# One core, four batches in turns: the MLP's leftover tile as full-array matmuls, and a new turn order

## Chip, core and metric

One core of a Trainium2 chip runs the whole program once. The metric is the device time of one execution in microseconds (us); the lowest spread the three runs of the kernel before show is 2063.88 to 2066.52 us.

## What is computed

Four independent sequences (batches) of 1024 tokens, width 256. First a recurrent attention block with a layer norm before and after, then two transformer layers with windowed attention and a gated MLP, then a layer norm and a residual. All of it in fp32. The change touches the MLP, which stands in each of the two layers:

```python
HID = int(DIM * 4 * 2 / 3)          # 682
h = (h - mu) / jnp.sqrt(var + 1e-05) * lg + lb
h = h @ w1 + b1                     # 256 -> 2 * 682
a, g = jnp.split(h, 2, axis=-1)
h = a * jax.nn.gelu(g, approximate=False)
x = x + h @ w2 + b2                 # 682 -> 256
```

682 hidden units are five tiles of 128 and a leftover of 42 (`HT` = 6 tiles, `HLAST` = 42).

## The kernel before

**Tiling.** A batch is walked in eight chunks of 128 tokens, in order, since the first block carries a state from chunk to chunk. Each batch (0 to 3, in the tables A, B, C, D) has its own tiles in SBUF and its own two PSUM banks (`psum0` to `psum3`, 1024 columns each, `BANK` = 512 the second one's first column). Weights are loaded once and stay.

**Turns.** Each engine runs four threads, one for each batch. A thread is a generator: `stage(s, l, u)` issues the instructions of stage `s` of layer `l` for batch `u` and gives up the engine at each `yield`. What lies between two yields is a turn here. The tables `PERIOD` and `BEGIN` say in which order an engine takes its turns: a letter is the batch that goes next. A period is one chunk's worth of turns of all four batches: on TensorE (PE) 4 x 53 = 212 turns, on VectorE (DVE) 256, on ScalarE (ACT) 156, on GpSimd (POOL) 102, on the DMA queue of SyncE (SP) 41. The batches are staggered, so a period has attention of one beside the MLP of another. `walk` issues the first periods and the last ones as straight code, and the five in between as a hardware loop with the chunk number in a register. Every engine works strictly through its own list; a turn that waits holds up all turns behind it on that engine.

**Waits.** `pe_done[u]`, `act_done[u]`, `dve_done[u]` and `pool_done[u]` count finished steps of a batch; a turn waits until the step before it, on another engine, is counted.

**Names of turns on PE**, with lines: the first block is `xT` (L741, transposes), `qT` (L753), `kT` (L762), `tok` (L773), `s1a`, `s1b` (L708), `cum` (L792, L793), `gcT` (L799), `o1` (L716, L722, L731), `shift` (L813), `tok2` (L773), `s2a`, `s2b` (L708), `o2`, `cproj` (L835). A layer is `hT` (L842), `v` (L851), `qk` (L861), `qkT` (L868), `sA`, `sB` (scores, L884), `p0` to `p3` (transposes of the probabilities, L902), `rdT` (L909), `av` (L919), `wo` (L928), `h2T` (L934), `w1g`, `w1a` (tiles 0 to 3 of both halves of the MLP's first product, L950), `w1g2`, `w1a2` (tiles 4 and 5) and `w2` (L964).

**On DVE** `A1a`, `A1b`, `A2a` mask the scores of the first block (L1004), `ss`, `t1`, `t2`, `rot`, `kn` make the rotated q and k (L1133 to L1162), `m0` to `m3` take a row maximum of two heads each (L1176, L1182), and `lnf`, `out`, `ln0` (L1001, L1253, L991 to L996) end one chunk of a batch and begin the next.

**Parts of the array.** TensorE's array has 128 rows (the contraction) and 128 columns (the weights' columns, the partitions of the output). Most matmuls here use all of it. Five kinds do not: L708 and L884 contract over 64 rows, L919 writes 64 columns, L722 and L731 write 32, and the MLP's leftover uses 42 columns in `w1g2` (L956: gate part at output partitions 0 to 41, the other half at 64 to 105, into the same 128 columns of PSUM) and 42 rows in `w2` (the last of L964's six tiles). In a trace 128\*42 means 128 rows and 42 columns, and each fp32 matmul that isn't a transpose has two records.

## Time and profile before

| what | value |
|---|---|
| median of three runs | 2064.7 us |
| the three runs | 2066.52, 2063.88, 2064.7 us |
| the profiled execution, its own time | 2065.39 us |
| its span in the trace | 2063.5 us |
| mean granted TensorE clock | 0.976 of full |
| PE busy | 1934.5 us, 94% |
| DVE busy | 1576.6 us, 76% |
| ACT busy | 1044.2 us, 51% |
| POOL busy | 725.2 us, 35% |

The profiled execution lies 0.7 us above the median. Busy time of PE is a sum of records whose ends are modelled; where the text needs the real cost of a matmul, it takes the distance from one group's start to the next one's start.

### The profile page before, as it was taken

The numbers are of one execution on the slowest core, as the hardware profiler recorded it, in microseconds if no ns is written. First come the engines' busy times: TensorE is split into PE (matmuls) and PEld (weight loads), VectorE is DVE, ScalarE is ACT, GpSimd is POOL, SyncE is SP. The second block draws the span as 40 slices with busy tenths as digits, with TensorE's granted clock in tenths as the row PEclk, the third lists the DMA queues.
The fourth block names the chain that finished last, engine by engine and source line by source line (L and its number), as shares of the span: only waits on it lengthen the run. The fifth ranks groups of instructions, "written<-read, shape, count | busy, mean of one in ns | idle before, by whom it ended". The sixth has DMA issues, their size and how long they took to land.

```text
span 2063.5 us, 45739 instructions
## 1 busy us (share of the span) xinstructions
PE 1934.5 (94%) x15232; PEld 1429.1 (69%) x15232; DVE 1576.6 (76%) x4815; ACT 1044.2 (51%) x2551; POOL 725.2 (35%) x1073
## 2 busy tenths in 40 slices
PE   6899998999989999899998999989999899998998
PEld 4576765768657676576765777657776576865776
DVE  7967789667886779967789677896778867798675
ACT  3365535565355643556435564255643556525563
POOL 2632255222452224522155222552214522254221
PEclk9999999999999999999999999999999999999999
DMA  6010100101001010010100101001010010100001
GB/s 217 2 36 26 44 24 1 46 17 56 12 12 36 17 57 12 12 36 17 57 12 12 36 17 58 11 12 36 17 57 12 12 36 17 62 6 15 32 15 45
DMA packets 58753, 64.50 MB, mean 31 GB/s; under 512 B 15996, under 2 KB 41104, under 8 KB 58512
## 3 DMA queue, kind: packets, MB, share of 16 engines
q1 hardware_dynamic: 53904, 57.24, 8.5%
q10 hardware_dynamic: 4608, 4.20, 0.6%
q8 instruction: 133, 2.18, 0.5%
q14 instruction: 108, 0.88, 0.1%
HBM read 19.43 MB, written 4.19 MB: 11 GB/s over the span
## 4 chain that ended last, share of the span: by engine, by line
PE 56%; DVE 21%; issue 15%; POOL 5%; ACT 1%; DVEq 0%; POOLq 0%; DMA 0%; SPq 0%
PE psum L950 10%; PE psum L964 6%; PE psum L902 5%; PE psum L861 5%; PE psum L928 4%; PE psum L919 4%; PE psum L884 4%; PE psum L851 3%; DVE big L1004 2%; DVE zz L1133 2%; PE psum L708 2%; DVE big L1155 2%; DVE big L1149 2%; PE psum L868 2%; PE psum L722 2%
## 5 line engine op out<-in xcount | busy, mean ns | idle before, releaser
L421 POOL TENSOR_TENSOR rstd<-ve,mhalf 128x1 f32<-128x1 f32 x192 | 112.4, 586 | 627.5 <-DVE ve L1218 376.6
L950 PE MATMUL psum<-hT,w 128*128 128x128 f32 x2560 | 324.0, 278 | 3.5 <-issue 3.3
L950 PEld LDWEIGHTS psum<-hT,w 128*128 128x128 f32 x2560 | 304.7, 193 | 29.5 <-issue 25.5
L569 ACT ACTIVATE big<-big,gr 128x256 f32<-128x256 f32 (+1 forms) x512 | 294.2, 578 | 48.9 <-DVE gr L1182 48.2
L538 POOL TENSOR_TENSOR zz<-zz,mhalf 128x16 f32<-128x16 f32 x64 | 186.3, 2911 | 170.4 <-DVE zz L1136 170.4
L861 PE MATMUL psum<-wqkv,hT 128*128 128x512 f32 x512 | 231.0, 594 | 0.0
L569 ACT ACTIVATE big<-psum 128x512 f32<-128x512 f32 (+2 forms) x192 | 136.4, 715 | 160.2 <-PE psum L861 137.9
L569 ACT ACT_TABLE_LOAD x151 | 193.7, 1283 | 35.0 <-issue 24.2
L1176 DVE CUSTOM_DVE_ANT_0 big<-psum,band 128x256 f32<-128x256 f32 (+1 forms) x512 | 187.8, 404 | 19.8 <-issue 19.2
L964 PE MATMUL psum<-w,big 128*128 128x256 f32 (+1 forms) x768 | 196.0, 397 | 3.3 <-DVE big L1235 3.3
L569 ACT ACTIVATE qT<-psum 128x512 f32<-128x512 f32 (+1 forms) x160 | 88.5, 553 | 203.4 <-PE psum L868 145.4
L964 PEld LDWEIGHTS psum<-w,big 128*128 128x128 f32 (+1 forms) x768 | 136.5, 190 | 60.0 <-issue 29.7
L569 ACT ACTIVATE big<-psum,b1g 128x128 f32<-128x128 f32 (+1 forms) x384 | 112.2, 365 | 122.7 <-PE psum L956 78.7
L861 PEld LDWEIGHTS psum<-wqkv,hT 128*128 128x128 f32 x512 | 95.4, 190 | 113.4 <-issue 112.1
L902 PE MATMUL psum<-ident,big 128*128 128x128 f32 x960 | 139.6, 283 | 31.2 <-DVE gr L1176 30.5
L1004 DVE TENSOR_TENSOR big<-psum,tri 128x1024 f32<-128x1024 f32 x128 | 153.9, 1217 | 16.1 <-PE psum L708 13.3
L1192 DVE COPY big<-psum 128x512 f32<-128x512 f32 (+1 forms) x128 | 83.8, 654 | 107.3 <-PE psum L902 107.1
L902 PEld LDWEIGHTS psum<-ident,big 128*128 128x128 f32 x960 | 110.5, 144 | 66.8 <-issue 33.5
L708 PE MATMUL psum<-big,V 64*128 64x512 f32 x512 | 147.4, 670 | 9.2 <-DVE big L1004 7.4
L543 POOL TENSOR_TENSOR qT<-gr,ones 128x512 f32<-128x512 f32 x64 | 74.0, 1156 | 214.7 <-DVE gr L1196 214.7
L1235 DVE SCALAR_TENSOR_TENSOR big<-psum,b1a,big 128x128 f32<-128x128 f32 (+1 forms) x384 | 115.7, 343 | 42.7 <-PE psum L950 29.1
L884 PE MATMUL psum<-K,qT 64*128 64x256 f32 (+1 forms) x1024 | 145.2, 395 | 1.8 <-DVE gr L1176 1.4
(141 smaller groups left out, 3710.6 us busy)
## 6 DMA issues: line engine op xcount, KB each, us to landing
...
```

Source lines behind the costliest of these rows:

```text
L421: g.tensor_tensor(rstd[u][:, :], ve[u][:, :], mhalf[:, 0:1], ALU.pow).then_inc(*I(u, name))
L538: g.tensor_tensor(rnorm[u][:, :], ssq[u][:, :], mhalf[:, :], ALU.pow).then_inc(*I(u, f"rnorm_{l}"))
L569: return nc.scalar.activation(out_, in_, func, **kw)
L708: ins = mm(psum[u][:, r * BANK:(r + 1) * BANK], k_rows[u][rows, t, :], sc[u][rows, BANK * t:BANK * (t + 1)], start=True, stop=True)
L861: ins = mm(S[:, n * BANK:(n + 1) * BANK], hT[u][:, k, 1 - k:1 - k + P], wqkv_s[l][:, k, n * INNER:(n + 1) * INNER], start=k == 0, stop=k = ...
L884: ins = mm(S[:, c0 + P * keys.start:c0 + P * keys.stop], qrT[u][rows, i, :], K[u][rows, slots, i, :], start=True, stop=True)
L902: ins = tr(S[:, c0:c0 + P], big[u][:, p0:p0 + P], ident[:, :])
L950: ins = mm(S[:, c + n * P:c + (n + 1) * P], w1_s[l][:, k, o + j * P:o + (j + 1) * P], hT[u][:, k, 1:P + 1], start=k == 0, stop=k == KD - 1)
L964: ins = mm(S[:, 0:D], big[u][0:m, 768 + j * P:768 + (j + 1) * P], w2_s[l][0:m, j, :], start=j == 0, stop=j == HT - 1)
L1004: v.tensor_tensor(kept_scores(u, half).rearrange("p (h n) -> p h n", h=LPT), psum[u][:, :].rearrange("p (h n) -> p h n", h=LPT), tri[:, No ...
L1176: ins = v.tensor_tensor_reduce(big[u][:, 256 * h + P * keys.start:256 * h + P * keys.stop], S[:, c0 + P * keys.start:c0 + P * keys.stop], ...
L1235: ins = v.scalar_tensor_tensor(big[u][0:m, 768 + j * P:768 + (j + 1) * P], a, b1a[l][0:m, j:j + 1], big[u][0:m, j * P:(j + 1) * P], ALU.ad ...
```

## The change

It has two parts. The first makes the MLP's leftover use the whole array. In `w1g2` the 42 + 42 columns of weights, with 22 zero columns between them, are stored side by side (`w1_tails`, 106 columns), so one matmul for each half of the contraction writes what four wrote. In `w2` the last tile contracts over 128 rows instead of 42, with 86 zero rows in the weights. Both kinds of zeros are written once by DVE at the start; `w1` arrives in four DMAs a layer instead of one, and the last rows of `w2` are loaded after the zeros, behind the other weights on SP's queue. The second part is a new set of tables for the turns of all five engines.

```diff
+HWHOLE = HID - HLAST
...
-    "pe": "BDBDABAACDCABCDCACBDDADCADCAACCAADACCBDCABBACDABDDCBACAABCDBCDCBBADBABDDBACBDDCAABCABDDACCDA"
...
+    "pe": "DBAADBCACABCADBBDCADBDCADCADBCABBADBCCACCDCABCACADCDDABAADCBCDCDBBDABBDDBACBDCABCDBADACCDAAB"
...
-    "pe": {"A": (0, 1), "B": (48, 0), "C": (0, 1), "D": (5, 1)},
+    "pe": {"A": (1, 1), "B": (47, 0), "C": (0, 1), "D": (5, 1)},
...
-        w1_s = [sb(f"w1_{l}", KD, 2 * HID) for l in range(DEPTH)]
+        w1_s = [sb(f"w1_{l}", KD, 2 * HWHOLE) for l in range(DEPTH)]
+        w1_tails = [sb(f"w1_tails_{l}", KD, P // 2 + HLAST) for l in range(DEPTH)]
...
-                    load(w1_s[l][:, :, :], w1[l].rearrange("(k p) n -> p k n", p=P), w_rest)
+                    w1r = w1[l].rearrange("(k p) n -> p k n", p=P)
+                    for i, o in enumerate((0, HID)):
+                        load(w1_s[l][:, :, i * HWHOLE:(i + 1) * HWHOLE], w1r[:, :, o:o + HWHOLE], w_rest)
+                        c0 = HALF * (1 - i)
+                        load(w1_tails[l][:, :, c0:c0 + HLAST], w1r[:, :, o + HWHOLE:o + HID], w_rest)
...
-                    load(w2_s[l][0:HLAST, HT - 1, :], w2[l, (HT - 1) * P:HID], w_rest)
...
+                sp.wait_ge(zeroed, ZEROED)
+                for l in range(DEPTH):
+                    load(w2_s[l][0:HLAST, HT - 1, :], w2[l, (HT - 1) * P:HID], w_rest)
...
                     if s == "w1g2":
                         for k in range(KD):
-                            for p0, o in ((0, HID), (HALF, 0)):
-                                ins = mm(S[p0:p0 + HLAST, P:2 * P], w1_s[l][:, k, o + HID - HLAST:o + HID],
-                                         hT[u][:, k, 1:P + 1], start=k == 0, stop=k == KD - 1, skip_group_check=True)
+                            ins = mm(S[0:HALF + HLAST, P:2 * P], w1_tails[l][:, k, :], hT[u][:, k, 1:P + 1],
+                                     start=k == 0, stop=k == KD - 1)
...
                     for j in range(HT):
-                        m = P if j < HT - 1 else HLAST
-                        ins = mm(S[:, 0:D], big[u][0:m, 768 + j * P:768 + (j + 1) * P], w2_s[l][0:m, j, :],
+                        ins = mm(S[:, 0:D], big[u][:, 768 + j * P:768 + (j + 1) * P], w2_s[l][:, j, :],
                                  start=j == 0, stop=j == HT - 1)
...
+            for l in range(DEPTH):
+                v.memset(w1_tails[l][:, :, HLAST:HALF], 0.0).then_inc(zeroed, 1)
+                v.memset(w2_s[l][:, HT - 1, :], 0.0).then_inc(zeroed, 1)
```

What the tables do is read from the order in which the built programs issue. Three places of the loop's body follow; numbers in the names are batches (0 to 3 for A to D) and layers, and rows of REGISTER_ALU only set a value to wait for.

On PE, where batch 2 has its `w1g2` of layer 0, before:

```order
L950 MATMUL psum0<-hT0,w1_0 128x128 x2
L940 REGISTER_ALU
L950 MATMUL psum2<-hT2,w1_0 128x128 x16
L942 REGISTER_ALU
L950 MATMUL psum2<-hT2,w1_0 128x128 x2
L956 MATMUL psum2<-hT2,w1_0 42x128 x4
L913 REGISTER_ALU
L919 MATMUL psum1<-big1,V1 64x128 x16
L868 REGISTER_ALU
```

And now, at the same place, `w1g2` of batches 0 and 2:

```order
L958 MATMUL psum2<-hT2,w1_0 128x128 x16
L950 REGISTER_ALU
L958 MATMUL psum0<-hT0,w1_0 128x128 x2
L963 MATMUL psum0<-hT0,w1_tails_0 106x128 x2
L950 REGISTER_ALU
L958 MATMUL psum2<-hT2,w1_0 128x128 x2
L963 MATMUL psum2<-hT2,w1_tails_0 106x128 x2
L874 REGISTER_ALU
L876 MATMUL psum3<-ident,big3 128x128 x8
```

Four narrow matmuls have become two that write 106 partitions, the two batches' turns stand side by side, and transposes of batch 3 follow instead of batch 1's 64-column `av`.

On PE, the `w2` turns of batches 0 and 2 in layer 0, before:

```order
L884 MATMUL psum3<-K3,qT3 128x256 x4
L961 REGISTER_ALU
L964 MATMUL psum0<-w2_0,big0 128x256 x6
L876 REGISTER_ALU
L884 MATMUL psum3<-K3,qT3 128x256 x4
L961 REGISTER_ALU
L964 MATMUL psum2<-w2_0,big2 128x256 x6
L891 REGISTER_ALU
```

And now:

```order
L968 REGISTER_ALU
L970 MATMUL psum0<-w2_0,big0 128x256 x6
L884 REGISTER_ALU
L892 MATMUL psum3<-K3,qT3 128x256 x4
L848 REGISTER_ALU
L850 MATMUL psum0<-ident,X0 128x128 x2
L968 REGISTER_ALU
L970 MATMUL psum2<-w2_0,big2 128x256 x6
L934 REGISTER_ALU
L936 MATMUL psum1<-wo_0,big1 128x256 x4
```

The count of matmuls is the same; batch 0's `hT` has moved up between the 64-row scores of batch 3 and batch 2's `w2`, and full-array work of batch 1 follows.

On DVE, the maxima `m2` and `m3` of batch 3 in layer 0 (`gr3` is where they land; the piece begins with the end of `m2`), before:

```order
L1182 SCALAR_TENSOR_TENSOR gr3<-gr3 128x2
L1097 REGISTER_ALU
L1098 TENSOR_TENSOR VE1<-psum1,X1 128x8x2x16
L1154 REGISTER_ALU
L1155 TENSOR_TENSOR big2<-big2 128x1024
L986 MEMSET carry3 128x1
L1176 ISA big3,gr3<-psum3,band 128x256
L1176 ISA gr3 128x1
L1176 ISA big3,gr3<-psum3,band 128x256
L1176 ISA gr3 128x1
L1181 REGISTER_ALU
L1182 SCALAR_TENSOR_TENSOR gr3<-gr3 128x2
```

And now:

```order
L1191 SCALAR_TENSOR_TENSOR gr3<-gr3 128x2
L995 MEMSET carry3 128x1
L1185 ISA big3,gr3<-psum3,band 128x256
L1185 ISA gr3 128x1
L1185 ISA big3,gr3<-psum3,band 128x256
L1185 ISA gr3 128x1
L1190 REGISTER_ALU
L1191 SCALAR_TENSOR_TENSOR gr3<-gr3 128x2
L1141 REGISTER_ALU
L1142 TENSOR_REDUCE zz2<-big2 128x16
```

`En` of batch 1 (L1098) and `rot` of batch 2 (L1155) stood between the two maxima; now `m3` follows `m2` at once, and batch 2's whole chain from `ss` (L1133, now L1142) on stands behind them.

## Rows read from the trace of the kernel before

**Rows 1.** The page: busy time of the engines; GB/s moved in 40 equal slices.

```profile
PE 1934.5 (94%) x15232; PEld 1429.1 (69%) x15232; DVE 1576.6 (76%) x4815; ACT 1044.2 (51%) x2551; POOL 725.2 (35%) x1073
...
GB/s 217 2 36 26 44 24 1 46 17 56 12 12 36 17 57 12 12 36 17 57 12 12 36 17 58 11 12 36 17 57 12 12 36 17 62 6 15 32 15 45
```

**Rows 2.** By stretch: length; busy PE, PEld, DVE, ACT, POOL; granted clock; DMA.

```profile
767.10:887.00 119.90, 107.67 (x947) 72.94 (x948) 101.21 (x286) 51.27 (x125) 55.42 (x91) 0.97 0.07 21
887.00:1023.80 136.80, 134.51 (x984) 105.53 (x982) 97.22 (x316) 80.64 (x195) 34.63 (x39) 1.00 0.10 32
```

**Rows 3.** Whom PE waited for, 767.1 to 887.0: total, times, longest.

```profile
PE psum L902 <- DVE gr L1176: 3.7, 1, 3.7
PE psum L792 <- DVE big L1004: 3.0, 3, 2.0
```

**Rows 4.** PE in order of time, 1006 to 1012.5: start, length, instructions.

```profile
1006.49 0.44 PE L773 MATMUL psum<-ident,V 128*128 128x128 f32 x2
1006.77 0.38 PE L934 MATMUL psum<-ident,hn 128*128 128x128 f32 x2
1006.99 0.61 PE L950 MATMUL psum<-hT,w 128*128 128x128 f32 x4
1007.53 0.64 PE L956 MATMUL psum<-hT,w 128*42 128x128 f32 x8
1008.10 1.99 PE L928 MATMUL psum<-wo,big 128*128 128x256 f32 x8
1009.93 2.84 PE L950 MATMUL psum<-hT,w 128*128 128x128 f32 x24
```

**Rows 5.** The same view, 1000 to 1006.

```profile
1000.49 3.74 PE L950 MATMUL psum<-hT,w 128*128 128x128 f32 x32
1004.07 0.60 PE L909 MATMUL psum<-ident,qT 128*128 128x128 f32 x4
```

**Rows 6.** The same view, 896 to 905.

```profile
896.54 1.89 PE L928 MATMUL psum<-wo,big 128*128 128x256 f32 x8
898.27 1.95 PE L950 MATMUL psum<-hT,w 128*128 128x128 f32 x16
900.15 1.14 PE L884 MATMUL psum<-K,qT 64*128 64x256 f32 x8
901.21 3.05 PE L964 MATMUL psum<-w,big 128*128 128x256 f32 x12
904.19 1.05 PE L950 MATMUL psum<-hT,w 128*128 128x128 f32 x7
```

**Rows 7.** The same view at the end of the loop's body.

```profile
1019.96 3.05 PE L964 MATMUL psum<-w,big 128*128 128x256 f32 x12
1023.79 2.05 PE L950 MATMUL psum<-hT,w 128*128 128x128 f32 x16 [0.78 <-issue]
```

**Rows 8.** All engines in order of time, 1104 to 1121.

```profile
1106.73 1.13 PE L884 MATMUL psum<-K,qT 64*128 64x256 f32 x8
...
1109.27 0.42 DVE L1176 CUSTOM_DVE_ANT_0 big<-psum,band 128x256 f32<-128x256 f32 x1
...
1113.38 1.97 PE L902 MATMUL psum<-ident,big 128*128 128x128 f32 x8 [3.71 <-DVE gr L1176]
```

**Rows 9.** DVE by line and form, 300 to 2000: busy, mean ns, idle before.

```profile
L1176 DVE CUSTOM_DVE_ANT_0 big<-psum,band 128x256 f32<-128x256 f32 x440 | 168.9, 421 | 16.2 <-issue 15.8
L1004 DVE TENSOR_TENSOR big<-psum,tri 128x1024 f32<-128x1024 f32 x103 | 123.9, 1217 | 11.8 <-PE psum L708 9.1 <-DVE X L1001 2.5
...
L1192 DVE COPY big<-psum 128x512 f32<-128x512 f32 x107 | 73.6, 688 | 90.6 <-PE psum L902 90.4
...
L1001 DVE TENSOR_SCALAR X<-X,mv,rstd 128x256 f32<-128x256 f32 x24 | 13.6, 567 | 0.4 <-POOL rstd L421 0.3
```

**Rows 10.** The chain that ended last, in the first 12 us: start, length.

```profile
5.17 4.09 DMA cw<-cT
```

**Rows 11.** Line L851, the first matmuls that need a layer's weights.

```profile
L851 PE MATMUL psum<-wqkv,hT x256: 592/592/697, 69.6 to 1995.7; 128*128 128x512 f32 x128
```

More of the change, by code:

```diff
@@ L77 @@
 PERIOD = {
-    "sp": "CBDDDAAADACCCCBBBBDDDDDAAAAACCCBBBBCCADAB",
-    "pool": "DCABACADDCDDCDACBAAABBCDDCDDBAADACBAACCBDCACACBCBBBDBBABBDBCBADDCDACCAABDCBCDBBAADDBABDCDDAA"
-          "BCBDCAAACC",
-    "act": "BACBDAACAACCDACCCACDAACCACBBBBBDBDBDAABACDBCCBABDDDDDACADAAACCACDCCCBBABDDCBADBABBDBBABDCDBC"
-          "CDDDCDDCDACABABCBDDAAACBCAAABDCBCACDADBCCDBDBBBDBADDBABACDCCDBDA",
-    "pe": "BDBDABAACDCABCDCACBDDADCADCAACCAADACCBDCABBACDABDDCBACAABCDBCDCBBADBABDDBACBDDCAABCABDDACCDA"
-          "CBACBBDCADDCBDDBACABDADABBDBCBDBACCCBDBCDADCDCADCCBDDAABCBDBCADABDBABCBAADBAACDDCCADDADCBABC"
-          "CDBCDBABDBBAABBDCABCCACACBDC",
-    "dve": "CCDACCCDCBDAAAAACCCBCACDDACDCADABCACDCBAABCABBDDCBCADCADBDBDAABABBACABADCCDBCDCCDCDBABAABDAD"
-          "ACBBCCDBCDAACBDAABCCDDBBACBCBDAABBDCCCDADBBABBBADCABBDCCBCDBBBBADDDDDBACDCDDDACBBBDDCCDCCCAA"
-          "AAACBCDABDABDAADCCAABABBDDCBBADDCCDDDABDBCABBACBDBBDCCDBABADBCBADCADADAA",
+    "sp": "BBDDDCDAAAACCCBBBBDDDDADAAACACCBCBDBBCACA",
+    "pool": "DCCACDCDCBAACBDBBAAACBDCDDCCDDADACBCAAAACDCABCBBBCDBBBBBACDBBDADDACACDBABACCBABCDDBABCADDDDA"
+          "CDBAAADBAC",
+    "act": "BAAACCADCCABACDBCACDCABBCBBBBACCBDBDDAAACDCBDCDBDDDABCDACAADAACCCCBCBBADACDBDBDBBDABDBCABCDA"
+          "CBDADADCABDCCDBDABDACABAAACCBACBDCCADBDCCBABBBADBDADBDDDCBDCCAAD",
+    "pe": "DBAADBCACABCADBBDCADBDCADCADBCABBADBCCACCDCABCACADCDDABAADCBCDCDBBDABBDDBACBDCABCDBADACCDAAB"
+          "CCBBDCACADADBDDBDBDCADBBDCAABBCCACDABBDCADACBDCADABCCBDDBABBADBCDACBDAABCAABDAACCDDACBCDDBCD"
+          "ABCABCAABDABBDDACDBBCBCCCDCA",
+    "dve": "DCCDCCCAACDAAACDAACBACBDACDDCACBBCBBBDBCACAADCBBBDBCCDBCADCACDDAACDCABACACABCDDDDCDBABAADDAB"
+          "ADDCBBCCBCDCBAABCCDDABBACBCDBBABCDCCAADDBBACBBBADDBBADABBCCCDBDBBDDDACABDDCADDCBBBDAAAAACCDD"
+          "BCBCACABDAACDCACADADCBBBABCBADCCDABABDBBCDDDDCDABACBBDDCDDABADAAABCDACBB",
 }
 BEGIN = {
[5 rows of a table removed]
[5 rows of a table added]
 }
@@ L220, in build @@
         MADE = 5 + 3 * UNITS
-        ZEROED = 1 + 3 * UNITS + DEPTH
+        ZEROED = 1 + 3 * UNITS + 3 * DEPTH
         MADE2 = 8
-        W_FIRST, GATES, W_REST = 16 * 4, 16 * 2, 16 * DEPTH * 18
+        W_FIRST, GATES, W_REST = 16 * 4, 16 * 2, 16 * DEPTH * 21
         class Prog:
@@ L944, in stage @@
                         pe.wait_ge(dve_done[u], at(dve_done, u, f"hid_{l}"))
-                    c, o = (0, HID) if s[2] == "g" else (BANK, 0)
+                    c, o = (0, HWHOLE) if s[2] == "g" else (BANK, 0)
                     for n, j in enumerate(HID_TILES[s[3:]]):
```

8 rows, old and new, of the table BEGIN are left out of this document.

## Prediction

> **What bounds the kernel now.** I read the page's busy times first: PE 94% of the span, DVE 76% [rows 1]. PE is the engine to look at, but a share over the whole span says nothing of where it waits, so I cut a period into two stretches and took the busy time of each [rows 2]. The first has 101 of PE's 212 turns, from batch B's `w1g` of layer 1 up to `w1g` of batch D in layer 0: the recurrent attention of all four batches and the beginning of layer 0. It takes 119.9 us, PE is busy 107.7 of them and DVE 101.2: both have gaps of more than 12 us, at different moments, so what sets the pace is the order in which they hand work to each other. The second has the other 111 turns and 7 of the 8 `w1g2` and of the 8 `w2` turns. There PE is busy 134.5 of 136.8 us: it sets the pace alone, and a microsecond less on PE is nearly a microsecond less in all. Third, the waits of PE in the first stretch: one wait of 3.7 us of `p0` for DVE's maxima, and 3.0 in three waits for a mask [rows 3]. The granted clock is 0.97 in the first stretch and 1.00 in the second [rows 2]: the half level (1.2 of 2.4 GHz) shows only where PE has gaps.
>
> **What the edits to the two products save.** I use distances between starts. Full-array matmul records of 128 columns follow each other every 3.58 / 32 = 0.112 us [rows 5], records of 256 columns every 1.73 / 8 = 0.216 us, as `wo` shows [rows 6].
>
> First the price of changing the part of the array in use. `wo` takes 1.83 us when it follows the 42-column group [rows 4] and 1.73 when it follows transposes of full size [rows 6]: 0.10 going in. `w1g` before 64-row scores takes 1.88 [rows 6], against 16 x 0.112 = 1.79: 0.09 going out. A change costs 0.20 us (0.197 unrounded) if a matmul follows. If two transposes follow it is 0.28 against 0.22 going in [rows 4], so 0.15 with the 0.09.
>
> *w1g2.* From its first start to that of `wo` 1.11 us [rows 4]; without the 0.09 going out, 1.02. It holds 4 full records, one change and 8 narrow ones, which run in pairs. Now it is 8 full records: 8 x 0.112 = 0.90. Saves 0.125 us a turn.
>
> *w2.* 904.19 - 901.21 = 2.98 us [rows 6], without 0.10 in and 0.09 out 2.79. Now 12 x 0.216 = 2.59. Saves 0.194 us a turn. The zero rows add nothing: the records stay 12, of 256 columns each.
>
> A rule of the Trainium skill speaks against the first edit: TensorEngine Tiling (Array Packing), section Theoretical Speedup, puts up to twice the speed on tiling where a dimension is 64 or less, and `w1g2` gives its two 64-column tiles up. The trace has four pairs there in 1008.10 - 1007.53 = 0.57 us, going in and out included, which agrees that a pair costs about one record [rows 4]. The 106 columns now hold both halves of a pair in one matmul, so by the rule as well nothing is lost on the matmuls, and nothing gained.
>
> **Changes of array between turns.** These I counted in the order on PE, by each turn's form, once around the period. Second stretch: 53 changes before (14 of them inside `w1g2` and `w2`, in the figures above; of the 39 between turns, 28 go to matmuls and 11 to transposes). After: 28 (21 and 7). First stretch: 53 before, 46 after; between turns 26 and 17 become 25 and 13. Some of this is the edits' own (a leftover no longer leaves the array narrow for the next turn), some the new order's, as at the `w2` turns shown.
>
> Sum of the second stretch: 7 x 0.125 + 7 x 0.194 + 7 x 0.197 + 4 x 0.149 = 4.2 us. First: 0.125 + 0.194 + 0.197 + 4 x 0.149 = 1.1. Together 5.3 us a period. A run has eight periods' worth of turns (five in the loop, the rest in straight code with the same tables): **8 x 4.2 = 33.8 and 8 x 1.1 = 8.9, together 42.7 us less work on PE.** The 33.8 I take in full, since PE has 2.3 us of gaps a period there. The 8.9 may vanish behind DVE: bound 0 to 8.9.
>
> **The new order on DVE.** The 3.7 us wait: scores `sB` of D start at 1106.73 and take 1.13 us, but DVE, still in `ss`, `t1`, `t2` of C, comes to `m2` at 1109.27; then it does `En` of B, `rot` of C and `m3`, and `p0` starts at 1113.38 [rows 8]. PE had only `shift`, `sA` of A and `tok2` to put between. Now DVE has none of C's turns ahead of `m2`, and `m3` follows it at once: four maxima of 0.42 us [rows 9] plus small reads, some 2.3 us after `sB`'s end, and PE has `gcT` and `o1` of B (0.2 + 1.6 us) between. That leaves about 0.5 of the 3.7. What is late next is `qkT` of C: its `ss`, `t1`, `t2`, `rot`, `kn` used to stand partly ahead of `m3` and now all stand behind it. From `kn` of D to `kn` of C, DVE's list loses two maxima turns of A (`m0`, `m1`: 4 x 0.42 + small, 1.8 us) and gains one copy (`p1` of D, 0.69 [rows 9]): C's chain is done 1.1 us earlier, no more. DVE has hardly a gap in this stretch of its list, so I book that: 8 x 1.1 = 9 us gained. Bounds: 0 (the wait moves whole) and 8 x 3.7 = 30.
>
> Against it: in the new DVE order `lnf`, `out` and `ln0` of B stand between the mask `A1a` of C and the mask `A2a` of D; before, they stood with other turns between and behind A's `O1`. A normalization of 256 columns is 0.57 us [rows 9], `out` is as wide, `ln0`'s three small ones together about 0.75 (estimate from the same row: one as wide, two tiny), so 1.9 us, and the mask itself is 1.22 [rows 9]. PE covers with `s1b` of C and `o1` of A, 2.7 us. I get D's second scores 0.8 us late: 8 x 0.8 = 6 us lost, bounds 0 and 8 x 1.9 = 15.
>
> **Small terms.** End of the loop's body: from C's `w2` to the next `w1g` 3.83 us for 2.98 of work, 0.78 idle with nothing to wait for [rows 7]: the branch is not hidden even by `w2`. Now `xT` of A stands between, but `w2` is 0.39 shorter: 0.4 us more in each of five passes, 2 us (0 to 4). At the start DVE writes four more zero tiles, well under 1 us; `qT` waits for the DMA of `cw` until 9.26 anyway [rows 10]. I book 0.5. The weights come in 6 more DMAs. Nearly all bytes of the start move in the first 51.6 us (217 GB/s, then 2) [rows 1], and the first turn that needs a layer's weights starts at 69.6 [rows 11]: nothing. If that cover were gone, each microsecond would count once.
>
> **Sum.** 2065.4 (the profiled execution) - 33.8 - 8.9 - 9 + 6 + 2 + 0.5 = 2022.2. That execution stands 0.7 above the median, so **2022 us**.
>
> **Rivals.**
>
> *A, as above*: 2005 to 2037. For it: 33.8 us stand in the stretch where PE has no gaps, and rest on distances that repeat in every period. 64%.
>
> *B, the new order also takes out waits of the first stretch.* There are 12.2 us of PE gaps and clock losses of 3% of 119.9, 3.6 us, a period [rows 2]. If the 3.7 us wait goes whole, -30 in place of -9, and the late mask costs nothing: 2022 - 21 - 6 = 1995. For it: the order shown does remove that wait's cause; against: DVE's work in the stretch stays 101 us, and the consumers move behind each other. The skill's page TensorE: Matmul & The Clock Gate, section on HAM oscillation, says that idle gaps between bursts of matmuls cost the full clock; the trace agrees as far as the 0.97 and 1.00 go, and B would get part of the 3.6 us back. 12%.
>
> *C, half is given back*: new waits of 2.6 us a period appear in the first stretch. 2022 + 21 = 2043, 2037 to 2060. 12%.
>
> *D, slower.* Place: the hand-over between PE and DVE in the recurrent attention, where C's `s1a` and `s1b` now have only `gcT` of A and `s2a` of D between them (1.3 us of cover for a mask of 1.22 plus both ends' latency), and D's `A2a` is behind `lnf`, `out`, `ln0`, of which `lnf` waits for POOL. If DVE's list is late there, everything behind it is late: `Gc`, `O1`, `dS1` of all batches. It decides from 5.3 us a period, the whole saving on PE; at 7 us a period it gives 2065 - 43 + 56 = 2078. Against it: A's and C's masks have more distance than D's, and the second stretch lets DVE catch up (97 of 136.8 us busy [rows 2]). 8%.
>
> *E, no change*, the edits' saving is just eaten: 2061 to 2069. That includes that the changes of array cost nothing on the path; rows 4 and 6 speak against it. 4%.
>
> **How the numbers follow.** No change means within 0.2%, 4 us, about what a measurement of this kernel can tell. A, B and C are faster: 88%. Same 4%, slower 8%. The range 1995 to 2055 leaves out half of B (6%), a sixth of C, and all of D and E (12%): 20%.
>
> **What the profile after would show.** `w1g2` 0.90 us and `w2` 2.59 from start to start where full-array turns follow, L963 in place of L956 with a record every 0.11 us. The second stretch 132 to 133 us, PE busy 98% or more in it. The first stretch 117 to 119; no wait of 3.7 us of `p0` (now L910), but one of 2 to 3 us of `qkT` (L876) for DVE. A wait of PE for L1013's masks of under 1 us. The period 250 to 252 instead of 256.7. I am wrong if full records with 106 columns or zero rows are spaced wider than 0.112 and 0.216, or if the first stretch grows by more than 2 us.

## The result

The changed kernel takes **1958.3 us** (four runs, 1956.5 to 1959.0), the kernel before 2064.3 beside it: ratio 0.9486, interval 0.9469 to 0.9502. It is 106 us faster; 42 were forecast, and 1958 lies below the range.

The page of the changed kernel, busy times first, answers to [rows 1]:

```profile
span 1954.8 us, 45246 instructions
PE 1855.3 (95%) x14976; PEld 1408.4 (72%) x14976; DVE 1580.1 (81%) x4819; ACT 1067.2 (55%) x2572; POOL 713.2 (36%) x1073
PEclk8999999999999999999999999999999999999999
```

PE is busy 79.2 us less than before (1934.5), and the span is 108.7 shorter (2063.5): 29.5 us are idle time that went. Of the 79.2, work is only about half. The mean granted clock of the whole run was 0.976 before and is 0.995 now, so 2 x 0.024 x 2063.5 = 99 us were spent at the half level (1.2 GHz) before, and 2 x 0.005 x 1954.8 = 20 are now. Work done at half level takes twice its time, so up to 40 us of busy time went that way. If the forecast's 42 us of work are right (an estimate, looked at again below), the 108.7 are about 42 of work, 37 of clock (79.2 - 42) and 29.5 of waiting.

Where in the period? The two tables move turns past the cuts that the prediction used, so the periods are cut anew at three places that both lists pass in the same state (the same turns of every batch behind them): PE's turns 209, 61 and 108, counted from 0. From 209 to 61 is the **start** (the first block of all four batches), 61 to 108 the **middle** (the place of the `p0` wait), 108 to 209 the **rest**, where PE has the MLPs and hardly waits. A loop period of before, and then the same period after; columns: stretch, its length, then busy us (and instructions) of each engine, clock, DMA share, GB/s.

```profile
1018.59:1099.21 80.62, 72.00 (x616) 47.81 (x614) 69.00 (x175) 27.84 (x60) 38.44 (x71) 0.96 0.06 17
1099.21:1153.03 53.82, 50.11 (x447) 37.35 (x446) 43.68 (x147) 29.42 (x78) 22.64 (x27) 0.97 0.09 33
1153.03:1275.35 122.32, 120.80 (x870) 94.80 (x869) 84.70 (x280) 74.66 (x182) 29.61 (x33) 1.00 0.09 30
```

```profile
965.87:1040.93 75.06, 67.55 (x611) 45.50 (x610) 68.74 (x166) 31.07 (x61) 38.51 (x68) 1.00 0.06 18
1040.93:1091.65 50.72, 48.37 (x444) 36.59 (x443) 43.43 (x143) 32.03 (x82) 20.70 (x26) 1.00 0.10 35
1091.65:1209.32 117.67, 117.15 (x845) 95.08 (x845) 86.86 (x293) 72.17 (x180) 29.57 (x37) 1.00 0.09 31
```

5.6 us less in the start, 3.1 in the middle, 4.7 in the rest: 13.3 a period, times eight 106. For the start the forecast had only a part of the 8.9 us of work, and a loss of 6 us for late masks. The clock is 1.00 in all three stretches, where it was 0.96 and 0.97 in the first two. In the changed kernel's next period the start takes 76.8 us at a clock of 0.98, so a stretch at the half level still comes now and then.

The waits of PE over the whole run (us in total, times, longest) answer to [rows 3]:

```profile
PE psum L716 <- DVE big L1013: 22.7, 24, 2.6
PE psum L821 <- DVE hT L1099: 20.2, 24, 1.3
...
PE psum L876 <- DVE big L1169: 2.9, 13, 0.5
```

`p0` (now L910) is gone from the list, and the 2 to 3 us wait of `qkT` (L876) that was to follow is not there: 0.5 at most. The masks (L1013) were to cost PE under 1 us at a time; they cost up to 2.6. The place itself on PE, to be read against [rows 8]:

```profile
1045.63 1.13 PE L892 MATMUL psum<-K,qT 64*128 64x256 f32 x8
1046.70 0.44 PE L807 MATMUL psum<-ident,hn 128*128 128x128 f32 x2
1047.26 0.71 PE L724 MATMUL psum<-qT,S 128*128 128x128 f32 x4
1047.90 1.08 PE L730 MATMUL psum<-big,VE 128*32 128x128 f32 x32
1048.80 0.31 PE L739 MATMUL psum<-VE,K 128*32 128x32 f32 x16
1049.04 0.66 PE L910 MATMUL psum<-ident,big 128*128 128x128 f32 x4
1049.53 1.04 PE L876 MATMUL psum<-ident,big 128*128 128x128 f32 x8
```

Scores `sB` of D at 1045.63, then `gcT` and `o1` of B, and `p0` of D at 1049.04 without a wait: 3.4 us after `sB`'s start, where it was 6.65.

The two edited products, in the second stretch, answer to [rows 4, 6]:

```profile
1188.84 2.39 PE L958 MATMUL psum<-hT,w 128*128 128x128 f32 x20
1191.07 0.60 PE L963 MATMUL psum<-hT,w_tails 128*106 128x128 f32 x4
1191.51 0.60 PE L910 MATMUL psum<-ident,big 128*128 128x128 f32 x4
...
1196.21 2.76 PE L970 MATMUL psum<-w,big 128*128 128x256 f32 x12
1198.88 0.44 PE L942 MATMUL psum<-ident,hn 128*128 128x128 f32 x2
```

24 records in 1191.51 - 1188.84 = 2.67 us are 0.111 each, the four of 106 columns (0.44) like the others: `w1g2`, eight of them, takes 0.89. `w2` takes 2.67 here, and between other full-array turns 2.59, the least and the commonest of its distances; beside 64-row scores it is 2.68 to 2.79.

### The profile page after: what moved, and what is told of

Same layout as the page of the kernel before. It is cut to its first block, busy times and chain, and to the rows that moved or that the text cites. A ratio compares the mean times of both kernels' runs of the same rounds, so it can differ in the third digit from the quotient of the medians.

```text
span 1954.8 us, 45246 instructions
## 1 busy us (share of the span) xinstructions
PE 1855.3 (95%) x14976; PEld 1408.4 (72%) x14976; DVE 1580.1 (81%) x4819; ACT 1067.2 (55%) x2572; POOL 713.2 (36%) x1073
## 4 chain that ended last, share of the span: by engine, by line
issue 41%; PE 30%; DVE 14%; POOL 10%; ACT 3%; DMA 1%; SPq 1%; POOLq 0%; DVEq 0%; ACTq 0%
PE psum L958 4%; PE psum L869 3%; POOL zz L546 3%; PE psum L716 3%; PE psum L927 3%; PE psum L910 2%; PE psum L936 2%; PE psum L970 2%; DVE big L1013 2%; PE psum L859 2%; POOL qT L551 2%; PE psum L843 1%; ACT L577 1%; POOL X L565 1%; PE psum L892 1%
## 5 line engine op out<-in xcount | busy, mean ns | idle before, releaser
L429 POOL TENSOR_TENSOR rstd<-ve,mhalf 128x1 f32<-128x1 f32 x192 | 106.1, 553 | 750.7 <-DVE ve L1227 477.2
L546 POOL TENSOR_TENSOR zz<-zz,mhalf 128x16 f32<-128x16 f32 x64 | 186.3, 2910 | 146.3 <-DVE zz L1145 146.3
L970 PE MATMUL psum<-w,big 128*128 128x256 f32 x768 | 178.2, 382 | 4.1 <-DVE big L1244 3.8
L577 ACT ACTIVATE hT<-psum 128x256 f32<-128x256 f32 x128 | 49.0, 383 | 243.7 <-PE psum L850 132.8
L716 PE MATMUL psum<-big,V 64*128 64x512 f32 x512 | 140.0, 640 | 35.5 <-DVE big L1013 22.7
L1013 DVE TENSOR_TENSOR big<-psum,tri 128x1024 f32<-128x1024 f32 x128 | 155.2, 1217 | 10.7 <-issue 6.8
L970 PEld LDWEIGHTS psum<-w,big 128*128 128x128 f32 x768 | 140.9, 190 | 29.8 <-DVE big L1244 13.3
L577 ACT ACTIVATE big<-psum,b1g 128x128 f32<-128x128 f32 (+1 forms) x384 | 111.1, 365 | 53.8 <-PE psum L958 29.8
L910 PE MATMUL psum<-ident,big 128*128 128x128 f32 x960 | 134.0, 275 | 0.2 <-DVE gr L1185 0.2
L892 PE MATMUL psum<-K,qT 64*128 64x256 f32 (+1 forms) x1024 | 133.3, 384 | 0.0
L577 ACT ACTIVATE V<-psum 128x512 f32<-128x512 f32 (+1 forms) x128 | 61.5, 487 | 126.7 <-PE psum L859 101.4
L910 PEld LDWEIGHTS psum<-ident,big 128*128 128x128 f32 x960 | 109.3, 141 | 25.1 <-issue 20.0
```

Source lines behind the costliest of these rows:

```text
L429: g.tensor_tensor(rstd[u][:, :], ve[u][:, :], mhalf[:, 0:1], ALU.pow).then_inc(*I(u, name))
L546: g.tensor_tensor(rnorm[u][:, :], ssq[u][:, :], mhalf[:, :], ALU.pow).then_inc(*I(u, f"rnorm_{l}"))
L577: return nc.scalar.activation(out_, in_, func, **kw)
L716: ins = mm(psum[u][:, r * BANK:(r + 1) * BANK], k_rows[u][rows, t, :], sc[u][rows, BANK * t:BANK * (t + 1)], start=True, stop=True)
L892: ins = mm(S[:, c0 + P * keys.start:c0 + P * keys.stop], qrT[u][rows, i, :], K[u][rows, slots, i, :], start=True, stop=True)
L910: ins = tr(S[:, c0:c0 + P], big[u][:, p0:p0 + P], ident[:, :])
```

## Experiments

All on the kernel before or the changed one, with before run beside them. The rows of a kernel with the new products have the changed kernel's line numbers, those with the old products before's. "Old" and "new" are the products and the tables of before and after. Ratios are to before, with their interval. The experiments ran in several rounds, and the median of before beside them moved between 2062.1 and 2065.0 us; so a difference of a few us between kernels of different rounds is uncertain by about 3 us. Positions in a list are counted from 0.

More names of turns. On DVE: `bd1` (L1044) forms a product of q with the head pattern for `s1a`, `K2T` the second set of keys, `rdot`/`rsum` sums for the gates, `O1`, `dS1` and `En` follow `o1` and lead to `shift`, `tok2` and `s2a`, `hid2` forms the second part of the hidden units for `w2`, `st_b` and `hn` are a layer norm. On POOL: `bd2` (L500) is the product for `s2a`, `rnorm` (L546) and `rstd` (L429) are inverse roots for `kn` and the norms. On ACT: `e0` and `e1` are the exponentials ahead of `p0` and `p1`, `K2tok` copies what `tok2` wrote.

### The two halves of the change

**e1_edits**: new products, old tables.

> The two edits to the products with the old turn tables. The theory that the gain has three parts (less work on PE, fewer waits, less time at the half clock) gives the edits only the first: changes of array between turns fall from 82 to 73 in a period with the old order, inside turns from 24 to 8, so 8 x (8 x 0.125 + 8 x 0.194 + 5 x 0.197 + 4 x 0.149) = 33 us less, some of it lost where PE waits for DVE anyway: 2030 to 2040 us. The rival, that the edits also unlock the waits because leftover tiles come earlier to ScalarE and DVE, gives under 2015. The half-clock stretches stay about as many as before (23).

2053.4 us, 0.9938 (0.9918 to 0.9957): 12 us, a third of the 33 us of work counted, and slower than both theories had it.

**e2_tables**: old products, new tables.

> The new turn tables with the old products. Three-part theory: waits and clock go with the tables, the work mostly stays (102 changes of array a period in place of 106, 6 us in all): 2064 - 106 + 37 = 1995, range 1985 to 2005, with a mean granted clock of 0.99 or more. The rival, that tables and edits only work together (the new order's distances are right only for the shorter turns), gives 2020 or more.

1982.1 us, 0.9593 (0.9574 to 0.9612): **83 us**, 13 more than the first theory's 1995 and clear of its rival. The order is the larger half, and the edits on top of it give 24 (1982.1 to 1958.3), as against 12 on the old order. PE's busy time tells work from waiting:

| kernel | span | PE busy | not busy | clock |
|---|---|---|---|---|
| before | 2063.5 | 1934.5 | 129.0 | 0.976 |
| e1_edits | 2051.8 | 1910.2 | 141.6 | 0.974 |
| e2_tables | 1982.1 | 1891.8 | 90.3 | 0.993 |
| after | 1954.8 | 1855.3 | 99.5 | 0.995 |

With the clock nearly full, the edits take 36.5 us of busy time away (e2_tables to after; up to 4 of them are clock, 0.993 to 0.995) and 9 come back as idle. On the old order they take 24.3 and 12.6 come back. So work taken from PE is not taken from the time in full, even at 94% busy: PE gets to the next hand-over earlier and waits there.

By stretch of one loop period, in us, as cut above:

| stretch | before | e1_edits | e2_tables | after |
|---|---|---|---|---|
| start | 80.62 | 79.65 | 75.04 | 75.06 |
| middle | 53.82 | 54.81 | 50.96 | 50.72 |
| rest | 122.32 | 120.71 | 120.44 | 117.67 |

The tables alone give 5.6, 2.9 and 1.9 us (times eight 83), the edits on top of them 0, 0.2 and 2.8 (times eight 24). On the old tables the edits give 1.0 and 1.6 in start and rest, and the middle takes 1.0 back, at a clock of 0.94 for 0.97.

One such hand-over shows in e1_edits, in some of the loop periods: before `w2` of B.

```profile
1291.26 2.13 DVE L1044 TENSOR_TENSOR big<-qT,head 128x512 f32<-128x512 f32 x2
1291.49 2.81 POOL L500 TENSOR_TENSOR big<-qT,head 128x512 f32<-128x512 f32 x2 [3.48 <-PE psum L739]
1293.32 1.13 DVE L1023 TENSOR_SCALAR V<-V 128x256 f32<-128x256 f32 x1
...
1296.15 0.62 DVE L1244 SCALAR_TENSOR_TENSOR big<-psum,b1a,big 128x128 f32<-128x128 f32 x2
...
1296.83 1.04 PE L970 MATMUL psum<-w,big 128*128 128x256 f32 x2 [2.17 <-DVE big L1244]
```

PE being earlier, POOL's `bd2` of D (L500) now falls on DVE's `bd1` of C (L1044). Both are slower together: 2.81 us where the same two take 2.04 in most periods of the kernel before, 2.13 for two where the median one takes 0.69, and L1023 1.13 for 0.28. The two products take 2.6 to 2.8 us in five periods of e1_edits, in one of before. `hid2` of B stands behind them and PE waits 2.17.

**f1_hid2**: that turn moved ahead, in e1_edits.

```diff
 dve, positions 16 to 19 of the period
-C Qm, C bd1, C K2T, B hid2_1
+C Qm, B hid2_1, C bd1, C K2T
```

> New products on the old table, and in DVE's list one change: hid2 of the fourth loop's MLP (unit B, second layer) stands ahead of the doubled-key product bd1 of C instead of behind it. Theory 1 (the saved 0.125 and 0.194 us a turn are lost because DVE's bd1 of C meets POOL's bd2 of D, so B's w2 waits 2.2 us for hid2): the wait of w2 goes and the time falls from e1_edits' 2053 us to 2035 to 2043. Rival (the savings are lost elsewhere, in waits that hold every period to a fixed length): 2050 to 2056, with the wait of w2 gone and the same time standing at a later turn.

2045.8 us, 0.9928 (0.9912 to 0.9944). The wait at L970, 11.5 us in all, is gone from the list. The median is 8 us lower, less than the 10 to 18 of theory 1, and as before beside it is 3 us lower too, some 5 are left; the two ratios' intervals overlap, so that a gain is likely and not shown. PE's idle time has fallen only from 141.6 to 139.5 us: `s1a` of C, which needs the `bd1` that now comes later, waits up to 1.4 us in three periods, and the masks' waits grow from 7.9 to 11.7 us. The collision itself stays (the two products take up to 3.38 us). So this hand-over is part of where the edits' time went, not all.

### The place of the `p0` wait

**e3_m3**: before, with DVE's side of the new order at this place alone.

```diff
 dve, positions 93 to 101
-C ss, B O1, B dS1, C t1, C t2, D m2, B En, C rot, D m3
+D m2, D m3, C ss, B O1, B dS1, C t1, C t2, B En, C rot
```

> The kernel before with one piece of DVE's order changed: in layer 0 the maxima m2 and m3 of batch D go ahead of batch C's ss, B's O1 and dS1, C's t1 and t2, B's En and C's rot. As the prediction had it, the 3.7 us wait of p0 shrinks to under 1 us and comes back behind it at shift, tok2 and C's qkT, net 0 to 1 us a period: 2056 to 2064. If a PE gap also costs half-clock time after it, another 1.7 us a period goes with the wait: 2043 to 2052. If the wait moves whole, 2064.

2091.8 us, 1.013 (1.0109 to 1.0151): **slower by 27**, which no theory had. DVE now waits for `sB` of D, which PE does no earlier, and `O1` of B is stuck behind it:

```profile
1124.76 0.44 PE L813 MATMUL psum<-ident,hT 128*128 128x128 f32 x2 [3.69 <-DVE hT L1090]
...
1129.35 0.90 PE L902 MATMUL psum<-ident,big 128*128 128x128 f32 x3 [1.71 <-ACT big L569]
```

The same 3.7 us stand at `shift` of B, and 1.7 more at `p0` for ACT. One engine's list can't be changed at this place alone.

**g1_pair**: DVE's side and PE's `sB` together.

```diff
 dve as in e3_m3; pe, positions 61 to 71
-D sA, C qk, B gcT, B o1, A qkT, D sB, B shift, ...
+D sA, C qk, D sB, B gcT, B o1, A qkT, B shift, ...
```

> The kernel before, with its old products and old table but for one place changed on two engines together: on DVE m2 and m3 of D ahead of ss of C, O1 and dS1 of B and t1, t2 of C (as in e3_m3), and on TensorE sB of D, whose result m2 and m3 read, ahead of gcT and o1 of B (which e3_m3 lacked). f3_undo put this place back in the changed kernel and lost 47 us. Theory 1 (the place is worth that much by itself, and an engine's list alone can't have it): 2015 to 2035 us, the wait of p0 for DVE gone. Rival (it needs the rest of the new table): 2050 to 2070.

2060.7 us, 0.9992 (0.9981 to 1.0003): **nothing**, the rival's result. The wait of `p0` for DVE is gone, but its place is taken by ACT, whose list has `K2tok` of B ahead of `e0` of D (17.1 us in 16 waits, first row), and waits of 2.0 us for masks and for POOL stay as they are:

```profile
PE psum L902 <- ACT big L569: 17.1, 16, 1.7
PE psum L792 <- DVE big L1004: 15.0, 17, 2.0
...
PE psum L799 <- POOL hn L476: 11.2, 8, 2.0
```

**f3_undo**: the same place put back in the changed kernel, on DVE and PE.

```diff
 dve, positions 93 to 101: the + line of e3_m3 back to its - line
 pe, positions 61 to 70
-D sA, C qk, D sB, B gcT, B o1, D p0, A qkT, B shift, B tok2, D p1
+D sA, C qk, B gcT, B o1, A qkT, D sB, B shift, B tok2, D p0, D p1
```

> The changed kernel with one place of its order put back: on DVE, m2 and m3 of D behind ss of C, O1 and dS1 of B, t1 and t2 of C, as before; on TensorE, sB of D behind o1 of B and the transposes of A, and p0 of D behind tok2 of B. Theory 1 (this place is a third of what the order gives): the wait of p0 for DVE comes back with 3 to 4 us in each period, half-clock stretches behind it, and the time is 1985 to 1998 us. Rival (the order gives its gain as a whole, with the place worth only what was booked for it, about 9 us): 1964 to 1972.

2005.4 us, 0.9722 (0.9707 to 0.9737): **47 us slower than the changed kernel**, from this place alone, and more than either theory gave. The wait is back, 3.4 us of `p0` for DVE:

```profile
1073.60 1.14 PE L892 MATMUL psum<-K,qT 64*128 64x256 f32 x8
1074.66 0.44 PE L821 MATMUL psum<-ident,hT 128*128 128x128 f32 x2
1074.93 0.38 PE L781 MATMUL psum<-ident,V 128*128 128x128 f32 x2
1078.74 1.54 PE L910 MATMUL psum<-ident,big 128*128 128x128 f32 x6 [3.43 <-DVE gr L1185]
```

and only the middle stretch has changed, 56.3 us for 50.7, with a clock of 0.94 in it; start (75.1 us) and rest (117.7) are those of after to 0.1 us:

```profile
1064.47:1120.74 56.27, 51.27 (x443) 38.16 (x442) 43.89 (x143) 32.20 (x82) 20.54 (x26) 0.94 0.09 32
```

So with a wait of 3.4 us come 5.6 us of time: PE's busy time for the same work grows by 2.9 (51.27 against 48.37), part of it at the half level, and its idle time by 2.7. The 5.6 are not this place's share of the change: the middle of before takes 53.8 us, 2.5 less than this one, and from before to after the middle gives 3.1 a period, 25 us. Undoing one place in an order made around it costs more than the place brought.

### What the clock costs by itself

**e4_fill** and **f2_fill** fill the wait in before with work that changes nothing; f2_fill also changes ACT's order.

```diff
+                    if s == "tok2" and u == 1:
+                        for n in range(14):
+                            t = n % LT
+                            mm(S[:, BANK + t * P:BANK + (t + 1) * P], K2T[u][:, t, :], ident[:, :], start=True,
+                               stop=True)
                     for t in range(LT):
...
 act, positions 47 to 49, in f2_fill only
-B K2tok, D e0, D e1
+D e0, D e1, B K2tok
```

> The kernel before with work added: 14 matmuls that write again what tok2 of batch B is about to write, in PE's queue just ahead of tok2, so that they fill 3.1 of the 3.7 us in which PE waits for DVE's maxima. Nothing is taken away. If the half clock after that gap costs time, a filled gap keeps the full clock and the kernel gets faster by 1 to 1.7 us a period, 8 to 14 us in all: 2050 to 2056, with some 7 half-clock stretches fewer. If the clock costs nothing on the path, the time stays at 2064 or goes up by as much as tok2's delay holds up s2a, 0 to 8 us.

> As e4_fill (the kernel before with 14 matmuls that rewrite tok2's own output ahead of tok2 of B, in the 3.7 us in which TensorE waits for p0 of D), but ScalarE takes e0 and e1 of D ahead of K2tok of B, so that the later tok2 no longer holds back D's exponentials. Theory 1 (a stretch at half clock behind each wait is itself a cost, about 1.7 us for every 3.4 us stretch): the stretches behind this wait go and the time is 2048 to 2056. Rival (the half-clock stretches fall where later waits take the time up again): 2061 to 2066, with less time at half clock and no gain.

e4_fill: 2069.2 us, 1.0022 (1.0009 to 1.0034), inconclusive: the clock rose from 0.976 to 0.985, but ACT took `K2tok` of B, now later, ahead of D's exponentials, and `p0` started later still. f2_fill: 2050.6 us, 0.9948 (0.9933 to 0.9963), as theory 1 had it: 11 us faster with 112 more matmuls (224 records, about 25 us in all), which stand in idle time. No run has ACT's new order without the filling, so this one doesn't show how much of the 11 us is the clock's.

**g2_undofill** does the same in f3_undo.

> As f3_undo (the changed kernel with the place of D's m2, m3, sB and p0 put back, 2005 us) and 14 matmuls that rewrite tok2's own output ahead of tok2 of B, in the 3.6 us in which TensorE waits for p0 of D. In f3_undo each period has a stretch of 6.8 us at half clock behind that wait. Theory 1 (of its 47 us about half is idle time, which the matmuls don't remove, and about half the clock's): 1980 to 1992. Rival (all of the 47 us is waiting, and what comes behind takes its time whatever the clock): 2002 to 2010 with the half-clock stretches gone.

1995.0 us, 0.9675 (0.9657 to 0.9693): 10 us less than f3_undo, the clock 0.994 for 0.980, and here nothing but the filling differs. The first line is f3_undo's, the second g2_undofill's:

```profile
PE 1882.6 (94%) x14976; PEld 1422.8 (71%) x14976; DVE 1583.6 (79%) x4819; ACT 1069.4 (53%) x2572; POOL 713.8 (36%) x1073
PE 1885.4 (95%) x15200; PEld 1434.1 (72%) x15200; DVE 1580.7 (79%) x4819; ACT 1069.4 (54%) x2572; POOL 712.0 (36%) x1073
```

PE's busy time, 1885.4, holds the 25 us of filling; without them it is 1860, 22 less than f3_undo's 1882.6. So some 10 of f3_undo's 47 us come back with the clock alone. That is less than the half that theory 1 gave it, between the two theories: part of the busy time won came back as waits, of `p0` and `s2a` for ACT, 12.8 us in all for 4.2 in f3_undo.

### The start of the period

**g4_early**: in the changed kernel, `cum` and `gcT` of D as close behind D's `s1b` on PE as before.

```diff
 pe, positions 0 to 13
-D s1b, B h2T, A qT, A kT, D cum, B w1g, C xT, A tok, C qT, A s1a, B w1a, C kT, A s1b, D gcT
+D s1b, B h2T, D cum, A qT, A kT, B w1g, C xT, A tok, C qT, D gcT, A s1a, B w1a, C kT, A s1b
```

> The changed kernel with TensorE's cum of D two turns and gcT of D three turns earlier in its list, so that they come as soon behind s1b of D as before the change. Theory 1 (what the order gives besides the place of p0 lies here, in distance between D's turns at the period's start): waits of 2 us at cum and about 2 us at gcT in each period, half-clock stretches behind them, 1985 to 2000 us. Rival (DVE's list sets the time here and TensorE only waits earlier for the same thing): 1956 to 1966.

2017.9 us, 0.9785 (0.9767 to 0.9803): **60 us slower** than the changed kernel, more than theory 1 gave. Only the start has changed, 84.1 us for 75.1, at a clock of 0.94; that is slower than before's start (80.6), so here too the 60 us are not the place's share of the change (5.6 us a period, 44 in all):

```profile
993.88:1077.99 84.11, 72.91 (x611) 49.67 (x610) 69.33 (x166) 31.30 (x61) 38.34 (x68) 0.94 0.06 16
```

`gcT`, moved ahead of four turns, brings 21.1 us of waiting for POOL (L807, eight times, 2.6 each), `cum`, moved ahead of two, 6.3 (L800):

```profile
PE psum L807 <- POOL hn L484: 21.1, 8, 2.8
...
PE psum L800 <- DVE big L1013: 6.3, 6, 1.4
```

### Do the two places add up?

**h1_place** sets the whole middle segment of the new table, on four engines, into the old one (new products); **h2_oldplace** the old segment into the new. Both tables pass the segment's ends in the same state.

```diff
 segment: pe 61 to 78, act 42 to 52, dve 80 to 106, pool 39 to 49
```

> The new products on the old table (e1_edits, 2053 us) with one segment of the new table set in on four engines at once, between points that both tables pass in the same state: TensorE's turns 61 to 78, ScalarE's 42 to 52, DVE's 80 to 106 and POOL's 39 to 49 (the place of sB, m2, m3 and p0 of D in the first layer). Theory 1 (the place is worth most of the order's gain by itself, and g1_pair lacked ScalarE's part, e0 and e1 of D ahead of K2tok of B): 2005 to 2020. Theory 2 (the waits only move until the start of the period is mended too): 2035 to 2050.

> The changed kernel (1958 us) with the same segment of the old table set in on the four engines, so that only the start of the period is of the new order. Theory 1 (the two places add up: 1958 plus what h1_place gains over e1_edits): with h1_place at 2010, 2000. Theory 2 (they don't add: each alone is worth little, both together much): 2015 to 2045.

h2_oldplace: 2001.7 us, 0.9705 (0.9685 to 0.9724). So on the new start the middle is worth 43. (Theory 1's 2000 rested on an h1_place of 2010, which didn't come.) h1_place: **2098.7 us**, 1.0165 (1.0142 to 1.0188). On the old start the same segment costs 45 against e1_edits. Neither theory had that. The trace shows one cause:

```profile
1110.67 1.50 POOL L429 TENSOR_TENSOR rstd<-ve,mhalf 128x1 f32<-128x1 f32 x1 [2.27 <-DVE ve L1005]
1112.13 2.90 POOL L546 TENSOR_TENSOR zz<-zz,mhalf 128x16 f32<-128x16 f32 x1
1115.07 0.69 DVE L1169 TENSOR_TENSOR big<-big,zz 128x512 f32<-128x512 f32 x1 [2.46 <-POOL zz L546]
1115.82 1.20 PE L876 MATMUL psum<-ident,big 128*128 128x128 f32 x8 [2.71 <-DVE big L1169]
```

POOL's `rnorm` of D (L546) stands in the new segment behind C's `rstd` (L429), which the old start delivers late; DVE waits, and PE waits 2.7 us at `qkT` of D.

**i1_nopool** takes POOL's part out, **j1_bd2** then puts one turn of it in (`bd2` of B ahead of `rnorm` of C), **j2_rest** takes all of the new order's middle, without that early part of POOL's.

```diff
 i1_nopool: h1_place without pool
 j1_bd2:    pool, positions 47 to 49: -C rnorm, B bd2, B O1_keep  +B bd2, B O1_keep, C rnorm
 j2_rest:   segment pe 61 to 103, act 42 to 72, dve 80 to 134, pool 47 to 63
```

> As h1_place (new products, old table, the segment of the new table set in, 2099 us) but with POOL's list left old: its segment of the new table puts rnorm of D behind a keep of A and the lnz rstd of C, which the old start of the period delivers late, and the trace of h1_place shows TensorE 2.7 us at the transposes of D's q and k for it in each period. Theory 1 (POOL's part is what made h1_place slow, and the place on TensorE, ScalarE and DVE is good for most of the gain by itself): 2005 to 2025. Theory 2 (POOL's part costs the difference, and without it the place gives little on the old start): 2035 to 2055.

> As i1_nopool (2083 us), and on POOL bd2 of B ahead of rnorm of C: i1_nopool's TensorE no longer waits for p0 of D, but waits 4.4 us at s2a of B in each period for this bd2, 33.7 us in the run. Theory 1 (with POOL's turn the fourth engine's part of the place is there, and the place gives its gain on the old start): 2010 to 2030. Theory 2 (another wait takes its place once more): 2045 to 2060.

> The new products on the old table with the whole rest of the first stretch from the new one: TensorE's turns 61 to 103, ScalarE's 42 to 72, DVE's 80 to 134, POOL's 47 to 63, so that nothing of the old order stands behind the place until the second stretch; the start of the period is old. Against e1_edits, 2053 us. Theory 1 (from the place on the new order gives its 43 to 47 us whatever stands ahead): 2005 to 2018. Theory 2 (it needs the new start of the period too): 2030 to 2055.

i1_nopool: 2082.7 us, 1.0098 (1.0076 to 1.0119), slower than both theories. POOL's part was 16 of the 45 us. The wait of `p0` of D is gone, POOL's `bd2` has its place:

```profile
PE psum L716 <- POOL big L500: 33.7, 8, 4.5
```

j1_bd2: 2067.2 us, 1.0018 (1.0007 to 1.0029), again past both theories, without that wait, but the segment ends just ahead of `p0` of A, and at this seam PE waits about 2 us a period for DVE (L910: 15.5 us in nine waits). j2_rest, without a seam there: 2051.5 us, 0.9948 (0.9931 to 0.9966), **the time of e1_edits** and theory 2's, though its PE list is the new one throughout the middle. The rest (120.7) is that of e1_edits, the start 1.4 us longer (81.0 for 79.7). Its middle, and PE's list at the end of it:

```profile
1094.78:1148.73 53.95, 48.78 (x444) 36.67 (x443) 44.19 (x147) 30.79 (x79) 21.20 (x27) 1.00 0.09 33
```

```profile
1140.33 1.95 PE L958 MATMUL psum<-hT,w 128*128 128x128 f32 x16
1144.60 1.09 PE L876 MATMUL psum<-ident,big 128*128 128x128 f32 x8 [2.32 <-DVE big L1169]
```

The clock is full in the middle, PE's work there is that of after (48.8 us), but at the next hand-over, `qkT` of B for DVE, 2.3 us are given back. Without them the middle would be 51.6 (an estimate by subtraction), against 50.7 of after. So the middle's order seems to do what it should on the old start too, and its gain ends at the next wait. Whether the old order of the rest or the old start makes DVE late there stays open.

### Does more come out of it?

**f4_edge**: the changed kernel, DVE's mask `A1a` of D from the head of its list (behind the loop's branch) to the end, between `st_b` and `hn` of B. **g3_o1**: also `O1` of C ahead of `rdot`/`rsum` of B. **h3_k2t**: also `hid2` of B and `O1` of D ahead of `K2T` of C.

In the changed kernel DVE comes to that mask like this, 1.69 us idle for nothing that the profile shows, while PE waits:

```profile
1215.13 1.23 DVE L1013 TENSOR_TENSOR big<-psum,tri 128x1024 f32<-128x1024 f32 x1 [1.69 <-issue]
```

```profile
1216.41 1.13 PE L716 MATMUL psum<-big,V 64*128 64x512 f32 x4 [2.56 <-DVE big L1013]
```

```diff
 dve; f4_edge, then g3_o1, then h3_k2t
-D A1a, C x2, ..., B st_b, B hn
+C x2, ..., B st_b, D A1a, B hn
-B rdot/rsum, C O1
+C O1, B rdot/rsum
-C K2T, B hid2_1, D O1
+B hid2_1, D O1, C K2T
```

> The changed kernel with one DVE step moved over the loop's edge: the mask A1a of D, first in DVE's list, stands between st_b and hn of B at the end of the list, where DVE waits 0.66 us for POOL's rstd, ahead of the branch. Theory 1 (TensorE's wait of 2.6 us for it at each period's start is a real cost, since nothing else of the period is late): 1938 to 1948 us. Rival (h2T of B takes the wait over, since hn of B now ends 1.2 us later): 1954 to 1960.

> f4_edge (1945 us) and on DVE O1 of C ahead of rdot and rsum of B, 1.2 us of work, since TensorE waits 1.3 us in every period at shift of C for it. Theory 1 (a TensorE wait in this stretch is time lost): 1935 to 1940. Rival (DVE is the bound of this stretch and the wait comes back at a later turn): 1943 to 1948.

> g3_o1 (1942 us) and on DVE hid2 of B and O1 of D ahead of K2T of C, 2.6 us of work, since TensorE waits 1.0 us in every period at shift of D for O1. Theory 1 (a TensorE wait is time lost): 1933 to 1938. Rival (DVE sets this stretch, and what K2T of C holds back waits instead): 1942 to 1950.

f4_edge: 1945.2 us, 0.9436 (0.9423 to 0.9449), as theory 1 had it: 13 us less, 10 by the ratios. The mask's waits fall from 22.7 us in all to 9.7; in their place come 4.4 us in four waits with no releaser in the profile, about one at each end of the loop's body. g3_o1: **1942.3 us**, 0.9418 (0.9403 to 0.9432), the fastest of all and faster than both kernels; 3 us for a wait of 1.3 a period, between its two theories: it is gone, and 0.5 of it stands one turn later. h3_k2t: 1964.1 us, 0.9521 (0.9504 to 0.9538), **22 slower** than g3_o1 and slower than both theories; the masks' waits have grown from 9.6 to 18.0 us, `tok2`'s waits for DVE from 5.1 us to the row below, and the 1.0 us at `shift` is still there:

```profile
PE psum L781 <- DVE K L1020: 11.4, 16, 3.3
```

So a wait of PE is worth moving when the other engine has a gap to do it in (f4_edge uses 0.66 us in which DVE waited for POOL anyway), and not when it comes at the cost of another turn in a full list.

## Why the prediction was wrong

**What bounds the kernel.** Right that PE's work sets the rest of the period and the order of hand-over the first stretch. Right also within the rest: on the new order the edits take 2.9 us of busy time from it (120.05 to 117.15) and 2.8 of its length. Wrong was the step from there to the whole: the edits were worth 12 us on the old order and 24 on the new, since the start and the middle gave little or nothing, or took time back.

**The edits' work.** Right: 0.89 and 2.59 us were measured for 0.90 and 2.59. e2_tables to after takes 36.5 off PE's busy time, or 33 (8 x 4.2) by the loop period above, where it falls from 237.2 to 233.1 at the full clock; 6 more of the 42.7 are counted for the order's own fewer changes of array. Edits and order together shorten the rest by 4.7 us a period, 37 us, where 33.8 were forecast for a second stretch cut a little longer. (Its own terms, 8 x 4.208, make 33.7.) The edits' part of that is 1.6 us a period on the old tables and 2.8 on the new.

**The new order on DVE: the step that failed.** Booked were 9 us of gain and 6 of loss. The tables gave 83, of which some 6 are fewer changes of array. Three things were wrong in it:

- *What follows the 3.7 us wait.* "`qkT` of C waits 2 to 3 us" didn't come: 0.5 at most. I let all of DVE's chain for C stand behind D's maxima in full, and took the wait as moved. The tables give the middle 2.9 us a period, 23 in all, where 9 were booked for it, and f3_undo loses 47 with this place, more than the upper bound of 30, which counted the wait alone. Only in the old surroundings (g1_pair, j2_rest) is it handed on, as I had it.
- *The clock.* It was rival B's, with 12%, and "part of 3.6 us a period". It went from 0.976 to 0.995 as waits of 2 to 4 us went. Its worth by itself, 10 us for the stretch behind one wait in each period (g2_undofill; f2_fill gains 11, with ACT's order changed too), is larger than any small term of the sum. The Trainium skill, TensorE: Matmul & The Clock Gate, HAM oscillation, says that idle gaps between bursts of matmuls cost the full clock; both runs agree, with a clock of 0.994 for 0.980 and 0.985 for 0.976 once the gap is filled.
- *The start.* I read one wait there, for the mask, and found a loss of 6. What the new table does there is to set three, eight and two turns of other batches between D's `s1b`, `cum`, `gcT` and `o1`, where one, five and four stood; `cum` and `gcT` need DVE and POOL in between. I didn't read that off the order. The start gives 5.6 us a period, and moving two turns of it back costs 60 us in all (g4_early).

**Small terms.** The end of the loop was booked at +2, bounds 0 to 4. The new order puts a wait of 2.6 us for the mask there in a pass, where before had 0.8 of idle time; f4_edge takes most of it out, for 10 to 13 us. So this term too was booked too small, against the direction of the result. Start and weights: nothing seen against them.

**Rivals.** B's direction happened, at more than twice its size: it stood 27 us under the forecast, the result 64. D's place was the right one to look at, with the wrong sign. C's range, 2037 to 2060, holds e1_edits and j2_rest, the same edits and the same middle in old surroundings. The period, forecast at 250 to 252 us, is 243.5.
